# The output product of a Mamba-2 block in three rounded passes with 512 flowing tokens, its operands split inside the loop

## The chip, the cores and the metric

The kernel runs on one NeuronCore of a Trainium2 chip. The core has five engines with a queue each: TensorE (matrix products into PSUM), VectorE, ScalarE, GpSimd and SyncE (here only the issuer of transfers). They meet through semaphores. The metric is device time of one execution in microseconds (us), the median of several runs. A profiled execution, which has a time of its own, stands beside it; its trace is what the numbers below are read from.

## The reference

The program is a two-layer decoder block on `x` of 4 sequences x 256 tokens x 256 features in float32. The part that the change touches is the first of its operations, a Mamba-2 block with 64 heads of 64 channels (4096 inner channels):

```python
proj = hidden_states @ in_proj_w
gate = proj[..., :D_INNER]
...
yh = (Y_diag + Y_off).reshape(b, l, H, P) + D_param[None, None, :, None] * x
yr = yh.reshape(b, l, D_INNER)
hidden = yr * jax.nn.silu(gate)
var = jnp.mean(hidden * hidden, axis=-1, keepdims=True)
hidden = hidden * lax.rsqrt(var + EPS) * norm_w
return hidden @ out_proj_w
```

Its last line, a product of 1024 tokens x 4096 channels with 4096 x 256 weights, is the output product. A layer norm of the sum with `x` follows, then a cross attention, a feed-forward, a bidirectional Mamba, a rotary attention and an expert network, all of them untouched here.

## The kernel before

`mamba2_setup` loads weights and makes tables that all steps need: the projections for B, C and dt, their convolution, and, on ScalarE, the scaling of the output weights. `m2_wo` (32 tiles of 128 channels x 256 outputs) is multiplied in place by the norm weight of each channel (`scale_out`, L893 to L896, 32 instructions, spread between ScalarE's other work).

`mamba2_heads` is the loop. A step g handles 128 channels (two heads) of one half of the tokens (512 tokens, two sequences). There are 64 steps, 32 channel tiles for the first half and 32 for the second, and a 65th that only finishes. Most of them run in two hardware loops with two steps per turn; steps 0 to 2, 31 to 38 and 63 are written out. The order on each engine is that of its `step` function, and engines wait by semaphores alone:

- **TensorE** (`step`, L1229): the projection of x in three passes of rounded parts (`w_high`, `w_low` against `x_high`, `x_low`, 512 columns) into `ps_x`; the heads' product `ps_y` of step g-1 from `G` and `xdt`; decay exponents `ps_diff` (`diffs`); the projection of the gate; the output product of step g-2 (`output`, L1188), four float32 products of 256 columns, with 128 tokens of `hidden` as the stationary operand and the weights flowing, so that `ps_out` is by token; `diffs` of the next step; the turn of `xs` into `ps_turn`.
- **ScalarE** (L1141): exponentials into `G` for the first sequence, evacuation of `ps_x` with the last tap into `conv` (L1160), the rounded part `w_high` of the next step's weights, the square of `hidden` of step g-2, exponentials for the second sequence, tanh of x (L1167), tanh of the gate (L1171).
- **VectorE** (L1292): three taps of the convolution (L1310) with the skip term in `ps_y` (L1321) after the first, `xs` (L1327), `hidden` of step g-1 (`hide_previous`, L1300), `gate` (L1334), `xdt` (L1342).
- **GpSimd** (L1102): `G` times `m2_cb` for the first sequence (L1108), `w_low` of the next step (L1097), `G` for the second sequence, the sum of squares of step g-2 (L1091).
- **SyncE** loads one weight tile of 256 KB per step.

`hidden`, `G`, `xs` and `gate` have two slots, q and 1-q. `ps_out` collects over 32 steps, is opened and closed by products with zeros, and is copied to `out_raw` at step 33 (`CLOSE`). Step 34 (`SUM`) sums the squares and makes the reciprocal root `rms_inv`; step 35 (`ADD`) adds `out_raw` times `rms_inv` to `x_tok` (L1370, four instructions of 128 x 256); step 36 (`NORM`) takes statistics. The second half ends at step 64 with the same adds straight from `ps_out`, while TensorE runs twelve products with zeros (L1288). The next part begins behind a barrier of all engines.

## Time and profile before

| | |
|---|---|
| median of 3 runs | 1491.2 us (1490.83 to 1491.75) |
| profiled execution | 1490.43 us, of which 1488.7 us span |
| TensorE busy | 1388.7 us, 93% |
| VectorE busy | 1079.9 us, 73% |
| ScalarE busy | 977.7 us, 66% |
| GpSimd busy | 785.1 us, 53% |
| output product (L1193), TensorE | 121.0 us busy in 512 passes, 379 ns each |
| G times m2_cb (L1108), GpSimd | 233.6 us in 128, 1825 ns each; 75.0 idle before, for ScalarE |
| taps (L1310), VectorE | 143.0 us in 192; 105.0 idle before, for ScalarE |
| scaling of the output weights (L895), ScalarE | 32 instructions, 498 ns in the middle |

The profile's page gives busy time, share of the span and count per engine, and then the costliest groups of instructions with the idle time of the engine just before them and who ended it. Durations of neighbours on one engine overlap by some hundredths of a microsecond, so a sum along an engine goes by starts. A float32 product stands as two passes in a trace. Setup lies from the start to 46 us, the head loop from there to 557 us. The clock granted to TensorE is 1.00 in the table when it is the full 2.4 GHz and 0.50 at 1.2 GHz; it is 0.970 in the mean of the span.

### The profile page before, as it was taken

To read this page: it belongs to the slowest core of one execution; us is meant where nothing else is said; L and a number is where in the kernel's file an instruction comes from. 1 tells how busy PE (TensorE), PEld (TensorE's weight loads), DVE (VectorE), ACT (ScalarE), POOL (GpSimd) and SP (SyncE) were. 2 spreads that over 40 slices of the span, in tenths; PEclk is the share of its full clock that TensorE was granted. 3 is DMA by queue.
4 is the path that set the end of the run, shared out by engine and by line. 5 is a ranking of instruction groups with operands and counts; after the bars stand their busy time and mean duration, and the time that the engine had idled before them with its cause. 6 is when DMAs were issued, how large, how long until landed. Compare 5 with 4: busy or idle time off the path is not lost. (4 is left out here: it accounts for less than half of the span.)

```text
span 1488.7 us, 23639 instructions
## 1 busy us (share of the span) xinstructions
PE 1388.7 (93%) x7384; PEld 910.5 (61%) x7384; DVE 1079.9 (73%) x1735; ACT 977.7 (66%) x2075; POOL 785.1 (53%) x629
## 2 busy tenths in 40 slices
PE   6799999999999997987999999999998999999974
PEld 2577777887787774534555535554557655566553
DVE  4576666777766668587999988899986666565536
ACT  6677777767777752498988957998962354544421
POOL 5578787877887764105988920798983000000011
PEclk9899999999999999998999999999999999999985
DMA  7111011111111002001000000300002000000001
GB/s 271 35 36 35 31 33 35 36 36 29 35 35 35 28 7 71 1 0 64 1 1 1 1 0 8 123 1 1 1 12 84 20 1 1 1 1 1 1 1 35
DMA packets 19629, 42.75 MB, mean 29 GB/s; under 512 B 4604, under 2 KB 7876, under 8 KB 18788
## 3 DMA queue, kind: packets, MB, share of 16 engines
q1 hardware_dynamic: 19556, 41.83, 8.6%
q8 instruction: 39, 0.64, 0.2%
q14 instruction: 34, 0.28, 0.1%
HBM read 40.58 MB, written 1.05 MB: 28 GB/s over the span
## 5 line engine op out<-in xcount | busy, mean ns | idle before, releaser
L1108 POOL TENSOR_TENSOR m2h_G<-m2h_G,m_cb 128x768 f32<-128x768 f32 x128 | 233.6, 1825 | 75.1 <-ACT m2h_G L1150 75.0
L1310 DVE SCALAR_TENSOR_TENSOR m2h_conv<-m2h_ps_x,m_vec,m2h_conv 128x506 f32<-128x506 f32 (+2 forms) x192 | 143.0, 745 | 113.4 <-ACT m2h_conv L1160 105.0
L1150 ACT ACTIVATE m2h_G<-m2h_ps_diff,m_minus_cum_tok 128x256 f32<-128x256 f32 (+1 forms) x512 | 173.8, 423 | 30.3 <-PE m2h_ps_diff L1226 29.9
L1981 POOL TENSOR_TENSOR fmr_state<-fmr_state,fmr_c_row 128x512 f32<-128x512 f32 x128 | 159.5, 1275 | 26.9 <-DVE fmr_state L2042 26.9
L1981 POOL TENSOR_TENSOR bmr_state<-bmr_state,bmr_c_row 128x512 f32<-128x512 f32 x128 | 159.8, 1277 | 22.8 <-DVE bmr_state L2042 22.8
L117 POOL TENSOR_SCALAR ran_ln_var_eps<-ran_ln_mean_var 128x2 f32<-128x2 f32 x4 | 1.0, 255 | 284.9 <-DVE ran_ln_mean_var L110 284.9
L2101 PE MATMUL fmr_ps_y<-fmr_state,ident 128*128 128x512 f32 x256 | 127.4, 598 | 0.2
L2101 PE MATMUL bmr_ps_y<-bmr_state,ident 128*128 128x512 f32 x256 | 126.7, 595 | 0.2
L1193 PE MATMUL m2h_ps_out<-m_wo,m2h_hidden 128*128 (+1 forms) x512 | 121.0, 379 | 0.1
L2042 DVE TENSOR_TENSOR_SCAN fmr_state<-fmr_decay,fmr_ps_inp 128x512 f32<-128x512 f32 x96 | 110.2, 1199 | 12.3 <-PE fmr_ps_inp L2089 8.7
L2042 DVE TENSOR_TENSOR_SCAN bmr_state<-bmr_decay,bmr_ps_inp 128x512 f32<-128x512 f32 x96 | 110.3, 1200 | 9.6 <-PE bmr_ps_inp L2089 6.2
L2726 ACT ACTIVATE late<-rah_ps_t 128x512 f32<-128x512 f32 x64 | 38.3, 598 | 113.3 <-PE rah_ps_t L2637 112.9
L1193 PEld LDWEIGHTS m2h_ps_out<-m_wo,m2h_hidden 128*128 128x128 f32 x512 | 96.7, 189 | 15.7 <-DVE m2h_hidden L1300 0.5
L1253 PE MATMUL m2h_ps_y<-m2h_G,m2h_xdt 128*64 128x256 f32 (+1 forms) x1024 | 100.6, 335 | 1.2 <-DVE m2h_xdt L1342 1.2
L1253 PEld LDWEIGHTS m2h_ps_y<-m2h_G,m2h_xdt 128*64 128x64 f32 x1024 | 74.1, 136 | 35.2 <-issue 23.7
L1097 POOL TENSOR_TENSOR m2h_w_low<-m_w,m2h_w_high 128x512 fp32r<-128x512 f32 x64 | 82.8, 1293 | 24.2 <-ACT m2h_w_high L1132 24.0
L2771 DVE TENSOR_REDUCE rah_minus_max<-rah_ps_s 128x2 f32<-128x512 f32 x64 | 41.1, 684 | 74.8 <-PE rah_ps_s L2626 74.8
L1160 ACT ACTIVATE m2h_conv<-m2h_ps_x,m_vec 128x512 f32<-128x512 f32 x64 | 49.8, 778 | 59.6 <-PE m2h_ps_x L1239 59.6
L2001 ACT ACTIVATE fmr_decay<-bm_dt,bm_A 128x510 f32<-128x510 f32 x128 | 84.9, 711 | 3.0 <-DVE fmr_state L2042 3.0
L2001 ACT ACTIVATE bmr_decay<-bm_dt,bm_A 128x510 f32<-128x510 f32 x128 | 84.7, 710 | 2.2 <-DVE bmr_state L2042 2.2
L1091 POOL TENSOR_TENSOR m2h_squares<-m2h_squares,m2h_square 128x512 f32<-128x512 f32 x62 | 79.5, 1283 | 3.4 <-ACT m2h_square L1137 3.4
L1327 DVE SCALAR_TENSOR_TENSOR m2h_xs<-m2h_ps_x,m2h_conv 128x512 f32<-128x512 f32 x64 | 44.3, 692 | 42.7 <-ACT m2h_ps_x L1167 42.7
(386 smaller groups left out, 3539.7 us busy)
## 6 DMA issues: line engine op xcount, KB each, us to landing
...
```

What stands on the lines that cost most here:

```text
L1091: pool.tensor_tensor(squares[:, :], squares[:, :], square[:, :], ALU.add).then_inc(square_added, 1)
L1097: pool.tensor_tensor(w_parts[1][:, q, :], w[:, q, :], w_parts[0][:, q, :], ALU.subtract).then_inc(w_split, 1)
L1108: pool.tensor_tensor(G[:, q, b, :, :], G[:, q, b, :, :], chip.m2_cb[:, 2 * half + b, :].unsqueeze(1).to_broadcast([P, 2, M2_BLOCKS]), ALU. ...
L1150: e = act.activation(G[:, q, b, h, lo:hi], ps_diff[:, n % 2, lo:hi], ACT.Exp, bias=chip.m2_minus_cum_tok[:, 4 * half + 2 * b + j, h, bass. ...
L1160: act.activation(conv[:, q, :, :].rearrange("p b t -> p (b t)"), ps_x[:, :], ACT.Identity, scale=vec[:, 3:4], bias=vec[:, 4:5]).then_inc(x ...
L1193: m = pe.matmul(ps_out[:, t // 2, t % 2, :], hidden[:, q, t * P:(t + 1) * P], wo, start=False, stop=False)
L1253: m = pe.matmul(ps_y[h * M2_P:(h + 1) * M2_P, b * SEQ + j * P:(b + 1) * SEQ], xdt[:, 2 * b + j, h, :], G[:, 1 - q, b, h, lo:hi], start=(j ...
L1310: m = dve.scalar_tensor_tensor(out=out, in0=ps_x[:, :].rearrange("p (b t) -> p b t", b=2)[:, :, 0:SEQ - back], scalar=chip.m2_vec[:, bass. ...
L1981: pool.tensor_tensor(state[:, j, :], state[:, j, :], c_row[:, S % 2, :], ALU.mult).then_inc(read_ready, 1)
L2001: act.activation(by_batch(decay[:, n % RING, :])[:, :, rest], by_batch(dt[:, c, tokens(S)])[:, :, rest], ACT.Exp, scale=A[:, S % BM_DS, c: ...
L2042: dve.tensor_tensor_scan(order(state[:, j, :]), order(decay[:, n % RING, :]), order(inp), 0.0, ALU.mult, ALU.add).then_inc(state_ready, 1)
L2101: pe.matmul(ps_y[:, c, :], chip.ident[:, :], state[:, j, :], start=False, stop=(S % BM_DS == LAST)).then_inc(added, 1)
```

## The change

The output product is turned round and split. The weights become the stationary operand and 512 tokens of `hidden` flow, so `ps_out` is by feature (2 x 128 features x 512 tokens). It runs in three passes per 128 features with operands rounded for TensorE: high x high, high weights x low hidden, low weights x high hidden. Both splits are made in every step: ScalarE rounds `hidden`, scaled by the norm weight (`round_hidden`), and the weight tile (`round_wo`); VectorE subtracts for the low parts (`split_out`). The scaling in setup is gone. `hide_previous` now waits for `round_hidden` in place of the output product. At each half's end the sums are copied to `out_raw` and turned by TensorE (`turn_out`), in steps 35 (`ADD`) and 36 (`ADD_2`) for the first half, two token tiles each, and after the last step for the second. `NORM` moves to step 37, and steps 37 and 38 of the second half are now written out.

```diff
-                act.wait_ge(wo_loaded, 16)
-
-                def scale_out(tiles):
-                    for ct in tiles:
-                        act.activation(chip.m2_wo[:, ct, :], chip.m2_wo[:, ct, :], ACT.Copy,
-                                       scale=chip.m2_nw[:, ct:ct + 1]).then_inc(wo_scaled, 1)
...
+        CLOSE, SUM, ADD, ADD_2, NORM = range(M2_CT + 1, M2_CT + 6)
...
+                def round_hidden(n, q, half):
+
+                    act.wait_ge(hidden_ready, n + 1)
+                    wait_if_positive(act, out_made, n - 1)
+                    act.activation(hidden_parts[0][:, q, :], hidden[:, q, :], ACT.Copy,
+                                   scale=chip.m2_nw[:, bass.ds(n - M2_CT * half, 1)]).then_inc(hidden_high_ready, 1)
+
+                def round_wo(n, q, half):
+                    wait_if_positive(act, out_made, n - 1)
+                    wo = chip.m2_wo[:, bass.ds(n - M2_CT * half, 1), :].rearrange("p a d -> p (a d)")
+                    act.activation(wo_parts[0][:, q, :], wo, ACT.Copy).then_inc(wo_high_ready, 1)
...
                         exps(0)
+                        finish_two_back(g, q, lambda n, slot: round_hidden(n, slot, half_two_back(g, prev)))
                         act.wait_ge(x_made, g + 1)
...
+                    if not is_step(g, 0):
+                        round_wo(g - 1, 1 - q, prev)
...
-                    pe.wait_ge(hidden_ready, n + 1)
-                    wo = chip.m2_wo[:, bass.ds(n - M2_CT * half, 1), :].rearrange("p a d -> p (a d)")
-                    for t in range(4):
-                        m = pe.matmul(ps_out[:, t // 2, t % 2, :], hidden[:, q, t * P:(t + 1) * P], wo,
-                                      start=False, stop=False)
+                    pe.wait_ge(hidden_low_ready, n + 1)
+                    pe.wait_ge(wo_low_ready, n + 1)
+                    for k in range(KD):
+                        for wo_part, hidden_part in ((0, 0), (0, 1), (1, 0)):
+                            m = pe.matmul(ps_out[:, k, :], wo_parts[wo_part][:, q, k * P:(k + 1) * P],
+                                          hidden_parts[hidden_part][:, q, :], start=False, stop=False)
...
+                def turn_out(ts, bank, done):
+
+                    pe.wait_ge(out_kept, KD * done)
+                    for t in ts:
+                        for k in range(KD):
+                            at = t % 2 * D + k * P
+                            m = pe.transpose(bank[:, at:at + P], out_raw[:, k, t * P:(t + 1) * P], chip.ident[:, :])
+                    m.then_inc(out_turned, 1)
...
+                    if is_step(g, ADD, ADD_2):
+                        pe.wait_ge(xdt_ready, g)
+                        turn_out((0, 1) if g == ADD else (2, 3), ps_turn, 1)
...
+                        if is_step(g, ADD, ADD_2):
+                            pe.wait_ge(out_read, 2 if g == ADD else 4)
...
-                for _ in range(12):
-                    pe.matmul(ps_g[:, :], zeros[:, 0:P], zeros[:, :], start=True, stop=True)
+                turn_out((0, 1), ps_x, 2)
+                turn_out((2, 3), ps_g, 2)
+                keep_busy()
...
+                def add_out(half, ts, bank):
+
+                    dve.wait_ge(out_turned, 2 * half + ts[0] // 2 + 1)
+                    for t in ts:
+                        x = chip.x_tok[:, 4 * half + t, :]
+                        dve.scalar_tensor_tensor(out=x, in0=bank[:, t % 2 * D:(t % 2 + 1) * D], scalar=rms_inv[:, t:t + 1],
+                                                 in1=x, op0=ALU.mult, op1=ALU.add).then_inc(out_read, 1)
...
-                        wait_if_positive(dve, out_made, g - 2)
+                        wait_if_positive(dve, hidden_high_ready, g - 2)
...
+                    def split_out(n, slot, half_n):
+
+                        tile = n - M2_CT * half_n
+                        dve.wait_ge(wo_high_ready, n + 1)
+                        wait_if_positive(dve, out_made, n - 1)
+                        wo = chip.m2_wo[:, bass.ds(tile, 1), :].rearrange("p a d -> p (a d)")
+                        dve.tensor_tensor(wo_parts[1][:, slot, :], wo, wo_parts[0][:, slot, :], ALU.subtract).then_inc(wo_low_ready, 1)
+                        dve.wait_ge(hidden_high_ready, n + 1)
+                        dve.scalar_tensor_tensor(out=hidden_parts[1][:, slot, :], in0=hidden[:, slot, :],
+                                                 scalar=chip.m2_nw[:, bass.ds(tile, 1)], in1=hidden_parts[0][:, slot, :],
+                                                 op0=ALU.mult, op1=ALU.subtract).then_inc(hidden_low_ready, 1)
...
+                    finish_two_back(g, q, lambda n, slot: split_out(n, slot, half_two_back(g, prev)))
                     if half is not None:
                         dve.wait_ge(x_evac, g + 1)
                     add_tap(0)
```

On VectorE, from the last instruction of one step of the loop to the second tap of the next, before; ISA and REGISTER_ALU rows are address code, and the waits are those of the instruction:

```order
L1342 TENSOR_TENSOR m2h_xdt<-m2h_ps_turn,m_dt_tok 128x512
L1316 REGISTER_ALU
L1310 ISA [waits m2h_x_evac]
L1310 SCALAR_TENSOR_TENSOR m2h_conv<-m2h_ps_x,m_vec,m2h_conv 128x2x253
L1321 REGISTER_ALU [waits m2h_y_made]
L1321 SCALAR_TENSOR_TENSOR m2h_ps_y<-m2h_xs,m_d,m2h_ps_y 128x512
```

and now:

```order
L1410 TENSOR_TENSOR m2h_xdt<-m2h_ps_turn,m_dt_tok 128x512
L1359 ISA [waits m2h_out_made,m2h_wo_high_ready]
L1359 TENSOR_TENSOR m2h_wo_low<-m_wo,m2h_wo_high 128x256
L1361 REGISTER_ALU [waits m2h_hidden_high_ready]
L1361 SCALAR_TENSOR_TENSOR m2h_hidden_low<-m2h_hidden,m_nw,m2h_hidden_high 128x512
L1380 REGISTER_ALU
L1373 ISA [waits m2h_x_evac]
L1373 SCALAR_TENSOR_TENSOR m2h_conv<-m2h_ps_x,m_vec,m2h_conv 128x2x253
```

The two subtractions stand between `xdt` and the first tap, the second of them behind a wait for ScalarE.

On ScalarE, from the tanh of x of one step of the loop to the first exponentials of the next, before:

```order
L1167 ACTIVATE m2h_ps_x<-m2h_conv 128x512 [waits m2h_conv_ready]
L1171 ACTIVATE m2h_tanh_g<-m2h_ps_g 128x512 [waits m2h_gate_ready,m2h_g_made]
L1148 ISA [waits m2h_y_made]
L1150 REGISTER_ALU [waits m2h_diff_made]
L1150 ACTIVATE m2h_G<-m2h_ps_diff,m_minus_cum_tok 128x256
```

and now:

```order
L1179 ACTIVATE m2h_ps_x<-m2h_conv 128x512 [waits m2h_conv_ready]
L1183 ACTIVATE m2h_tanh_g<-m2h_ps_g 128x512 [waits m2h_gate_ready,m2h_g_made]
L1148 ISA [waits m2h_out_made]
L1148 ACTIVATE m2h_wo_high<-m_wo 128x256
L1159 ISA [waits m2h_y_made]
L1161 REGISTER_ALU [waits m2h_diff_made]
L1161 ACTIVATE m2h_G<-m2h_ps_diff,m_minus_cum_tok 128x256
```

The rounding of the weights stands ahead of the exponentials that GpSimd's first product of the next step waits for; the rounding of `hidden` stands behind them (the fourth piece of the diff).

## Rows read from the trace of the kernel before

**Rows 1.** Busy us by stretch: PE, PEld, DVE, ACT, POOL; clock, DMA share, GB/s.

```profile
62.00:301.00 239.00, 237.97 (x1606) 189.29 (x1604) 164.31 (x249) 174.03 (x403) 189.60 (x124) 1.00 0.11 34
```

**Rows 2.** Timeline of ScalarE: start, us, instruction; steps 2, 33, 39, 63.

```profile
65.61 0.78 ACT L1160 ACTIVATE m2h_conv<-m2h_ps_x,m_vec 128x512 f32<-128x512 f32 x1 [1.10 <-PE m2h_ps_x L1239]
...
305.09 0.78 ACT L1160 ACTIVATE m2h_conv<-m2h_ps_x,m_vec 128x512 f32<-128x512 f32 x1 [0.69 <-PE m2h_ps_x L1239]
...
355.38 0.78 ACT L1160 ACTIVATE m2h_conv<-m2h_ps_x,m_vec 128x512 f32<-128x512 f32 x1 [1.09 <-PE m2h_ps_x L1239]
...
540.33 0.78 ACT L1160 ACTIVATE m2h_conv<-m2h_ps_x,m_vec 128x512 f32<-128x512 f32 x1 [0.69 <-PE m2h_ps_x L1239]
```

**Rows 3.** Timeline of ScalarE, one pair of ordinary steps in the loop.

```profile
96.66 0.78 ACT L1160 ACTIVATE m2h_conv<-m2h_ps_x,m_vec 128x512 f32<-128x512 f32 x1 [0.86 <-PE m2h_ps_x L1239]
...
100.58 0.60 ACT L1167 ACTIVATE m2h_ps_x<-m2h_conv 128x512 f32<-128x512 f32 x1 [0.78 <-DVE m2h_conv L1310]
101.12 0.58 ACT L1171 ACTIVATE m2h_tanh_g<-m2h_ps_g 128x512 f32<-128x512 f32 x1
102.10 1.36 ACT L1150 ACTIVATE m2h_G<-m2h_ps_diff,m_minus_cum_tok 128x256 f32<-128x256 f32 x4 [0.40 <-PE m2h_ps_diff L1226]
104.50 0.78 ACT L1160 ACTIVATE m2h_conv<-m2h_ps_x,m_vec 128x512 f32<-128x512 f32 x1 [1.04 <-PE m2h_ps_x L1239]
```

**Rows 4.** Timeline of VectorE in the same steps.

```profile
97.59 0.75 DVE L1310 SCALAR_TENSOR_TENSOR m2h_conv<-m2h_ps_x,m_vec,m2h_conv 128x506 f32<-128x506 f32 x1 [1.55 <-ACT m2h_conv L1160]
...
101.21 0.69 DVE L1327 SCALAR_TENSOR_TENSOR m2h_xs<-m2h_ps_x,m2h_conv 128x512 f32<-128x512 f32 x1 [0.67 <-ACT m2h_ps_x L1167]
...
103.01 0.68 DVE L1342 TENSOR_TENSOR m2h_xdt<-m2h_ps_turn,m_dt_tok 128x512 f32<-128x512 f32 x1
```

**Rows 5.** Timelines of TensorE and of GpSimd in the same steps.

```profile
102.09 0.60 PE L1279 MATMUL m2h_ps_turn<-ident,m2h_xs 128*128 128x128 f32 x4
...
98.03 1.29 POOL L1097 TENSOR_TENSOR m2h_w_low<-m_w,m2h_w_high 128x512 fp32r<-128x512 f32 x1 [0.32 <-ACT m2h_w_high L1132]
...
103.53 1.83 POOL L1108 TENSOR_TENSOR m2h_G<-m2h_G,m_cb 128x768 f32<-128x768 f32 x1 [0.61 <-ACT m2h_G L1150]
```

**Rows 6.** Timeline of TensorE: last projections and output product of a step.

```profile
300.32 0.39 PE L1239 MATMUL m2h_ps_g<-m_x_low,m2h_w_high 128*128 128x512 f32 x1
...
300.55 0.39 PE L1239 MATMUL m2h_ps_g<-m_x_high,m2h_w_low 128*128 128x512 f32 x1
...
300.78 1.89 PE L1193 MATMUL m2h_ps_out<-m_wo,m2h_hidden 128*128 128x256 f32 x8
...
302.50 0.22 PE L1221 MATMUL m2h_ps_diff<-m_cum_parts,sel 96*128 96x128 bf16 x1
```

**Rows 7.** Line 1370 (ns min/median/max), then timelines of VectorE and GpSimd.

```profile
L1370 DVE SCALAR_TENSOR_TENSOR x_tok<-m2h_out_raw,m2h_rms_inv,x_tok x4: 472/990/2049, 329.0 to 332.8; 128x256 f32<-128x256 f32 x4
L1370 DVE SCALAR_TENSOR_TENSOR x_tok<-m2h_ps_out,m2h_rms_inv,x_tok x4: 474/474/483, 555.4 to 556.6; 128x256 f32<-128x256 f32 x4
...
328.96 0.48 DVE L1370 SCALAR_TENSOR_TENSOR x_tok<-m2h_out_raw,m2h_rms_inv,x_tok 128x256 f32<-128x256 f32 x1
...
329.35 3.48 DVE L1370 SCALAR_TENSOR_TENSOR x_tok<-m2h_out_raw,m2h_rms_inv,x_tok 128x256 f32<-128x256 f32 x2
...
329.13 1.99 POOL L1108 TENSOR_TENSOR m2h_G<-m2h_G,m_cb 128x768 f32<-128x768 f32 x1 [0.68 <-ACT m2h_G L1150]
331.11 1.44 POOL L1097 TENSOR_TENSOR m2h_w_low<-m_w,m2h_w_high 128x512 fp32r<-128x512 f32 x1
```

**Rows 8.** Timelines of ScalarE and of VectorE in the setup.

```profile
24.83 2.51 ACT L895 ACTIVATE m_wo<-m_wo,m_nw 128x256 f32<-128x256 f32 x6 [1.92 <-DMA m_wo<-in_m_wo]
...
32.49 0.58 ACT L909 ACTIVATE late<-m2s_ps_dt 128x512 f32<-128x512 f32 x1
...
38.10 1.22 DVE L959 SCALAR_TENSOR_TENSOR m2s_tanh<-m2s_tanh,m2s_conv 128x1024 f32<-128x1024 f32 x1 [3.49 <-ACT m2s_tanh L905]
39.24 1.22 DVE L966 TENSOR_TENSOR m2s_rest<-m2s_cum,m2s_high 128x1024 f32<-128x1024 f32 x1
```

More of the change, by code:

```diff
@@ L993, in mamba2_heads @@
         w_parts = [sb(n, [P, 2, M2_W], F32R) for n in ("w_high", "w_low")]
-        out_raw = sb("out_raw", [P, 4, D])
+        wo_parts = [sb(n, [P, 2, D], F32R) for n in ("wo_high", "wo_low")]
+        hidden_parts = [sb(n, [P, 2, HALF_TOK], F32R) for n in ("hidden_high", "hidden_low")]
+        out_raw = sb("out_raw", [P, KD, HALF_TOK])
         conv = sb("conv", [P, 2, 2, SEQ])
@@ L1345, in step @@
                     if is_step(g, CLOSE):
-                        dve.wait_ge(out_closed, 1)
-                        for t in range(2):
-                            dve.tensor_copy(out_raw[:, 2 * t:2 * t + 2, :], ps_out[:, t, :, :]).then_inc(out_kept, 1)
+                        keep_out(1)
                     if is_step(g, NORM):
```

69 lines of the change are left out of this document (40 added, 29 removed).

## The prediction

> **What bounds the kernel now.** The change touches the 64 steps of one part, the head loop. I looked first at the table of busy time by stretch: over a long stretch of steps TensorE is busy 237.97 of 239.00 us, at full granted clock [rows 1]. That invites the thought that TensorE alone sets the period. One instruction per step, ScalarE's evacuation of ps_x (`m2h_conv`, L1160), gives that period by its starts: from step 2 to 33 there are 31 periods in 239.48 us, from 39 to 63 24 in 184.95 [rows 2], so 55 ordinary periods at 424.43/55 = 7.717 us, and 50.29 us for the six around the turn of the halves (33 to 39).
>
> Then I followed one step through the timelines of the other engines, because a busy bound says nothing about the chain beside it. The tanh of x starts at 100.58, xs at 101.21 for 0.69, so xs is there at 101.90; TensorE turns it from 102.09 [rows 3 to 5]. With 0.05 for the semaphore (an estimate; xs itself starts 0.03 after the tanh's end) the turn could have begun at 101.95. So the chain evacuate, three taps with the skip term among them, tanh, xs, turn, project has only some 0.14 us of slack a step. VectorE's idle time (1.55 us ahead of tap 0 [rows 4]) and ScalarE's (1.04 ahead of the evacuation [rows 3]) lie before the new x is there; behind it the chain is nearly as long as TensorE's work.
>
> **The change part by part.** I write t for the start of the tanh of x in a step, and count from it.
>
> 1. TensorE's output product takes 1.72 us (first matmul 300.78, next group 302.50); afterwards six rounded matmuls of 512 columns, as in the projections, which start every 0.23 us (300.32, 300.55) [rows 6], 1.37. TensorE sheds 0.35 us a step, of which the chain would let 0.14 through.
>
> 2. ScalarE gets a rounding of hidden (512 elements) between the first exponentials and the evacuation, taken at 0.6 (its tanhs of that size take 0.60 and 0.58 [rows 3]); the 1.04 of idle time there holds it. And a rounding of the weight tile (256), 0.40: six of that shape take 2.51 us in setup [rows 8], (2.51 - 0.08)/6 with the overlap of 0.08 by which one starts before the last has ended. This one stands ahead of the next exponentials and delays them.
>
> 3. VectorE gets two subtractions a step, `wo_low` (256 elements) and `hidden_low` (512), ahead of tap 0. Alone they would take 0.47 (the same size in [rows 7]) and, with 1.22 for 1024 elements [rows 8] and so some 0.97 ns an element, 0.72. That is 1.19, and fits into the 1.55.
>
> But both read two operands from SBUF, and GpSimd is multiplying G then. VectorE's other instructions of an ordinary step read at most one there. The exception is in step 35, four adds that read `out_raw` and `x_tok`; their rows decide my forecast. The same add from ps_out takes 474 ns at the end; in step 35 the four range from 472 to 2049. The first runs from 328.96 to 329.44; G starts at 329.13 and takes 1.99 instead of 1.83, to 331.12. The second starts at 329.35 and ends at 331.40, 0.28 after G, the time of 256 elements. The third waits for GpSimd's `w_low`, which asked at 331.11 and ends at 332.55: second and third end at 329.35 + 3.48 = 332.83 [rows 7]. Each waits for the whole of the other's instruction.
> The Trainium skill ("SBUF — State Buffer", section "Who interferes with whom") has this as a rule: a VectorE instruction with two SBUF inputs and a GpSimd instruction that reads SBUF exclude each other, and the one that starts first holds the ports to its end. It speaks against this change: with it the sum is the one below, without it the fourth case's, 47 us less; the rows of step 35 agree with it.
>
> So who asks first? ScalarE: tanh of the gate at t+0.54, over to the next at t+1.04 (0.58 less the overlap), weight rounding to t+1.44, four exponentials, 1.36, to t+2.80, G 0.07 later (102.10, 103.53 [rows 3, 5]) at t+2.87. VectorE: xs at t+0.63, then hidden, gate and xdt at 0.60 each (101.21 to 103.01 for the three starts [rows 4]), `wo_low` at t+3.03. G is first by 0.16. It ends at t+4.70, `wo_low` at t+4.98. `hidden_low` is next in VectorE's queue, dispatched at t+4.91. GpSimd's `w_low` competes: it starts 1.37 after the evacuation (96.66, 98.03 [rows 3, 5]), and that comes 3.92 after t (100.58, 104.50 [rows 3]), less the 0.14 that TensorE no longer costs and less 0.15 in every other step (this period, 7.84, holds a loop's end; with a mean of 7.72 the other of each pair is that much shorter): t+5.00 at the soonest. I take it that `hidden_low` goes first. It ends 0.53 after `wo_low`, t+5.51; tap 0 starts 0.07 sooner, and the next tanh 2.99 after tap 0 (97.59, 100.58 [rows 3, 4]). The period is 5.44 + 2.99 = **8.43 us**, 0.71 over the 7.717. Over 55 periods: **+39.2**.
>
> 4. The six periods at the turn. VectorE copies ps_out as before. In steps 35 and 36 TensorE turns the sums and waits for two adds from PSUM, so the turn of x comes 2.0 later (hidden, gate 1.2, two adds 0.85); the evacuated x would be there some 1.2 before tap 0 can start, so 0.8 shows, twice. The statistics in step 37 push `wo_low` behind G's end by some 1.3. 6 x 8.43 + 1.6 + 1.3 = 53.5 against 50.3: **+3.2**.
>
> 5. The end of the part. Two pairs of subtractions and hidden's last rounding stand ahead of the last product: 1.2 for the first pair, 0.6 and 0.7 for the last, less 0.7 for two shorter products, +1.8. Copies to SBUF and eight transposes run beside the root of the mean squares and put another 1.0 in front of the same four adds: **+2.8**, bounds 1 and 5. The zero matmuls, two runs of six for one of twelve, lie beside VectorE.
>
> 6. Setup. 32 scalings leave ScalarE. VectorE waits 3.49 us for its second tanh (38.10), which stands behind scalings; ScalarE is free for it from the end of the copy, 32.49 + 0.58 [rows 8], so that whole wait goes: **-3.5**. The chain runs on from there to the setup's end. Bounds: nothing, if a transfer is late next, and -6.
>
> The sum is 39.2 + 3.2 + 2.8 - 3.5 = +41.7 on the profiled execution's 1490.43: 1532.1. The median of the runs is 0.8 above that execution: **1533 us**.
>
> **The rivals.**
> *The weight half slips in first.* Only 0.16 us decides between G and `wo_low`, and ScalarE's address code could take that. Then `wo_low` ends at t+3.50, G 1.68 after it (331.12 less 329.44 [rows 7]), `hidden_low` at t+5.71, and the period is 8.63: 0.20 x 61 = 12 more, **1545**.
> *GpSimd slips in between the two.* `w_low` before `hidden_low` costs 1.15 a step (332.55 less 331.40 [rows 7]): in every other step, the ones without a loop's end, +35, **1568**; in all, +70, **1603**. For it: step 35. Against it: there it asked 0.22 before the third add's dispatch, here some 0.1 after.
> *The step is not blocked.* VectorE's work then fits in and the chain sets the period: -0.14 x 55 = -7.7, with +3.2, +2.8 and -3.5: **1486**. For it: these are other tensors and other moments than step 35's, nothing more.
> *TensorE alone bounds*, the chain giving way too: -0.35 x 55 = -19.3, **1474**. The 0.14 of slack speaks against it.
>
> **How the numbers follow.** Forecast 0.48, weight half first 0.12, GpSimd in between 0.25 (half of it in all steps), not blocked 0.12, TensorE alone 0.03. About 0.2%, 3 us, is what a measurement of this kernel can tell from no change. Slower by more: 0.48 + 0.12 + 0.25 = 0.85. A quarter of the fourth case (1482 to 1491) lies within it: 0.03; faster 0.12. The range, from 1518 (a period of 8.2) to 1605, leaves out the last two cases, 0.15, and the edges. The likeliest case by itself: 1523 to 1541.
>
> **What would show it.** Right: a period of 8.4; `wo_low` at some 1.9 us, ending 0.28 after G; `hidden_low` at 0.6 to 0.7; `w_low` at 1.7 instead of 1.29; TensorE waiting near 1 us a step for xs; the setup over 3.5 sooner. `hidden_low` at 1.7 and a period of 9.6 show the third case, both subtractions at their short times the fourth. The sum is wrong if GpSimd's instruction holds the ports for a part of its time only, or if the order at t+2.9 or t+4.9 is the other.

## The result: 2.8% slower, and the profile after

The changed kernel takes 1533.1 us (median of 4 runs, 1532.2 to 1536.0) against 1491.2 for the kernel before (median of 4, 1490.8 to 1491.8). The ratio is 1.028, its 95% interval 1.027 to 1.030. The profiled execution took 1533.58 us, with 1531.8 of span: 43.1 us more than the 1490.43 that the prediction started from.

I cut both traces at the same instructions. The evacuation of the x of a step is L1160 before [rows 2] and L1172 after; the next part begins with its first turn (L223, at 558.28 before).

| stretch | before | after | difference | predicted |
|---|---|---|---|---|
| start to first evacuation (setup) | 51.80 | 46.69 | -5.1 | -3.5 |
| steps 0 to 2 | 13.81 | 13.81 | 0 | 0 |
| 55 ordinary periods | 424.43 | 464.09 | +39.7 | +39.2 |
| six periods at the turn of the halves | 50.29 | 54.56 | +4.3 | +3.2 |
| evacuation of step 63 to the next part | 17.95 | 22.26 | +4.3 | +2.8 |
| the rest | 930.4 | 930.4 | 0 | 0 |
| sum | 1488.7 | 1531.8 | +43.1 | +41.7 |

That the untouched rest is 930.4 us in both is in part chance: in eleven of the twelve experiments below it took 927.0 to 930.9 in the profile, and 936.5 in the twelfth (setup_alone).

The marks of the changed kernel (timelines of ScalarE and TensorE: start, us, instruction, idle time before it and who ended it), first those of steps 0, 2, 33, 39 and 63, then the next part's first instruction:

```profile
46.69 0.78 ACT L1172 ACTIVATE m2h_conv<-m2h_ps_x,m_vec 128x512 f32<-128x512 f32 x1 [1.74 <-PE m2h_ps_x L1263]
60.50 0.78 ACT L1172 ACTIVATE m2h_conv<-m2h_ps_x,m_vec 128x512 f32<-128x512 f32 x1 [0.18 <-PE m2h_ps_x L1263]
321.36 0.78 ACT L1172 ACTIVATE m2h_conv<-m2h_ps_x,m_vec 128x512 f32<-128x512 f32 x1 [0.18 <-PE m2h_ps_x L1263]
375.92 0.78 ACT L1172 ACTIVATE m2h_conv<-m2h_ps_x,m_vec 128x512 f32<-128x512 f32 x1 [0.39 <-PE m2h_ps_x L1263]
579.15 0.78 ACT L1172 ACTIVATE m2h_conv<-m2h_ps_x,m_vec 128x512 f32<-128x512 f32 x1 [0.18 <-PE m2h_ps_x L1263]
601.41 0.63 PE L223 MATMUL md_ps_turned<-ident,x_tok 128*128 128x128 f32 x4 [1.28 <-PEq L50]
```

(321.36 - 60.50 + 579.15 - 375.92) / 55 = 8.44 us, where the kernel before has 7.717. TensorE is no longer full. This is the row of busy time for the stretch 62:301, which answers to [rows 1] (columns as there), and under it the groups of the page and of the tile views that bear on VectorE, GpSimd and TensorE's wait (busy and mean ns, or min/median/max ns):

```profile
62.00:301.00 239.00, 216.31 (x1418) 160.25 (x1417) 216.03 (x285) 181.28 (x425) 183.48 (x114) 1.00 0.10 31
L1359 DVE TENSOR_TENSOR m2h_wo_low<-m_wo,m2h_wo_high x64: 398/1826/1839, 60.1 to 591.7; 128x256 fp32r<-128x256 f32 x64
L1361 DVE SCALAR_TENSOR_TENSOR m2h_hidden_low<-m2h_hidden,m_nw,m2h_hidden_high x64: 737/740/2345, 61.8 to 592.5; 128x512 fp32r<-128x512 f32 x64
L1096 POOL TENSOR_TENSOR m2h_w_low<-m_w,m2h_w_high 128x512 fp32r<-128x512 f32 x64 | 99.4, 1553 | 36.6 <-ACT m2h_w_high L1131 36.6
L1307 PE MATMUL m2h_ps_turn<-ident,m2h_xs 128*128 128x128 f32 x256 | 41.8, 286 | 54.7 <-DVE m2h_xs L1391 50.5
```

TensorE is busy 216.31 of 239.00 us, where it was 237.97, and its turn of x has waited 50.5 us in all for VectorE's `xs`. `wo_low`, 256 elements, takes 1.83 us in the median and 0.40 at the least. `hidden_low` takes its own 0.74 in nearly every step. The next rows are one ordinary step, the timeline of all engines thinned to what the prediction spoke of. It answers to [rows 3 to 5]; t, the start of the tanh of x, is 158.04.

```profile
158.04 0.60 ACT L1179 ACTIVATE m2h_ps_x<-m2h_conv 128x512 f32<-128x512 f32 x1 [1.47 <-DVE m2h_conv L1373]
159.06 0.41 ACT L1148 ACTIVATE m2h_wo_high<-m_wo 128x256 fp32r x1
...
159.36 1.34 ACT L1161 ACTIVATE m2h_G<-m2h_ps_diff,m_minus_cum_tok 128x256 f32<-128x256 f32 x4
...
160.48 0.68 DVE L1410 TENSOR_TENSOR m2h_xdt<-m2h_ps_turn,m_dt_tok 128x512 f32<-128x512 f32 x1
160.78 1.84 POOL L1107 TENSOR_TENSOR m2h_G<-m2h_G,m_cb 128x768 f32<-128x768 f32 x1 [1.05 <-ACT m2h_G L1161]
161.08 1.82 DVE L1359 TENSOR_TENSOR m2h_wo_low<-m_wo,m2h_wo_high 128x256 fp32r<-128x256 f32 x1
161.71 0.78 ACT L1172 ACTIVATE m2h_conv<-m2h_ps_x,m_vec 128x512 f32<-128x512 f32 x1 [0.39 <-PE m2h_ps_x L1263]
...
162.83 0.74 DVE L1361 SCALAR_TENSOR_TENSOR m2h_hidden_low<-m2h_hidden,m_nw,m2h_hidden_high 128x512 fp32r<-128x512 f32 x1
163.09 1.63 POOL L1096 TENSOR_TENSOR m2h_w_low<-m_w,m2h_w_high 128x512 fp32r<-128x512 f32 x1 [0.47 <-ACT m2h_w_high L1131]
163.49 0.73 DVE L1373 SCALAR_TENSOR_TENSOR m2h_conv<-m2h_ps_x,m_vec,m2h_conv 128x506 f32<-128x506 f32 x1
...
166.46 0.60 ACT L1179 ACTIVATE m2h_ps_x<-m2h_conv 128x512 f32<-128x512 f32 x1 [1.61 <-DVE m2h_conv L1373]
...
167.84 0.65 PE L1307 MATMUL m2h_ps_turn<-ident,m2h_xs 128*128 128x128 f32 x4 [0.86 <-DVE m2h_xs L1391]
```

G starts at t+2.74 and `wo_low` at t+3.04. G ends at 162.62; `wo_low` ends at 162.90, 0.28 later. `hidden_low` follows, 0.74, and tap 0 starts at t+5.45. The evacuated x was there at 162.49, a whole microsecond sooner. From tap 0 to the next tanh it is 2.97, and TensorE, with its shorter product done, idles 0.86 us until `xs` is there.

### The profile page after: what moved, and what is told of

It is laid out like the page before. It is cut to its first block and busy times, and to the rows that moved or that the text cites. A ratio compares the mean times of both kernels' runs of the same rounds, so it can differ in the third digit from the quotient of the medians.

```text
span 1531.8 us, 23903 instructions
## 1 busy us (share of the span) xinstructions
PE 1385.4 (90%) x7272; PEld 880.4 (57%) x7272; DVE 1220.8 (80%) x1865; ACT 1016.6 (66%) x2171; POOL 803.5 (52%) x629
## 5 line engine op out<-in xcount | busy, mean ns | idle before, releaser
L1096 POOL TENSOR_TENSOR m2h_w_low<-m_w,m2h_w_high 128x512 fp32r<-128x512 f32 x64 | 99.4, 1553 | 36.6 <-ACT m2h_w_high L1131 36.6
L1359 DVE TENSOR_TENSOR m2h_wo_low<-m_wo,m2h_wo_high 128x256 fp32r<-128x256 f32 x64 | 108.7, 1698 | 0.0
L1179 ACT ACTIVATE m2h_ps_x<-m2h_conv 128x512 f32<-128x512 f32 x64 | 38.5, 602 | 95.8 <-DVE m2h_conv L1373 95.8
L1307 PE MATMUL m2h_ps_turn<-ident,m2h_xs 128*128 128x128 f32 x256 | 41.8, 286 | 54.7 <-DVE m2h_xs L1391 50.5
```

The source lines that it names most:

```text
L1096: pool.tensor_tensor(w_parts[1][:, q, :], w[:, q, :], w_parts[0][:, q, :], ALU.subtract).then_inc(w_split, 1)
L1359: dve.tensor_tensor(wo_parts[1][:, slot, :], wo, wo_parts[0][:, slot, :], ALU.subtract).then_inc(wo_low_ready, 1)
```

## Experiments

What had to be told apart: does the step grow because VectorE waits for GpSimd's instruction when it reads two operands from SBUF (the theory), or because VectorE and ScalarE have more to do, or because TensorE's order has changed? And what bounds the step once the block is gone? Each ratio below is against the kernel before, run beside it on the same chip.

### The same instructions, one operand from PSUM

```diff
-dve.tensor_tensor(wo_parts[1][:, slot, :], wo, wo_parts[0][:, slot, :], ALU.subtract)
+dve.tensor_tensor(wo_parts[1][:, slot, :], ps_turn[:, 0:D], wo_parts[0][:, slot, :], ALU.subtract)
...
-dve.scalar_tensor_tensor(out=hidden_parts[1][:, slot, :], in0=hidden[:, slot, :],
+dve.scalar_tensor_tensor(out=hidden_parts[1][:, slot, :], in0=ps_turn[:, :],
```

> The changed kernel, but in both of VectorE's subtractions the first operand comes from ps_turn (PSUM) instead of from m2_wo and hidden (SBUF). The low parts hold wrong numbers, so this kernel leaves out part of the output product; every other instruction, size and wait stands as before. Theory (each instruction of VectorE with two SBUF operands waits for the whole of GpSimd's): wo_low takes 0.40 us and hidden_low 0.74, G stays 1.83, tap 0 waits for the evacuated x again, and the chain tanh, xs, turn, project, evacuate, taps sets the period at some 7.6 instead of 8.43. Sum on the 1490.4 of the kernel before: setup -5.1, 55 periods -0.14 each (-7.7), turn of the halves +3, tail +3: 1484 us (1480 to 1491). Rival (VectorE's and ScalarE's added work lengthens the step, whatever the operands): the period stays at 8.4 and the time at 1533.

Measured: **1484.6 us**, ratio 0.995 (0.993 to 0.996). Tile views of this kernel:

```profile
L1358 DVE TENSOR_TENSOR m2h_wo_low<-m2h_ps_turn,m2h_wo_high x64: 397/415/418, 61.7 to 545.9; 128x256 fp32r<-128x256 f32 x64
L1360 DVE SCALAR_TENSOR_TENSOR m2h_hidden_low<-m2h_ps_turn,m_nw,m2h_hidden_high x64: 735/751/752, 62.0 to 546.8; 128x512 fp32r<-128x512 f32 x64
```

Both instructions are there 64 times, at 0.42 and 0.75 us in the middle, and none takes longer. The period is 7.64 in the first half and 7.69 in the second. ScalarE's two roundings, VectorE's two subtractions and TensorE's new product are all still in, so they are hidden. So the 48.5 us between this kernel and the changed one come from where the other operand lay.

### Only the weight half from PSUM

The first of the two edits alone.

> The changed kernel, but only wo_low reads ps_turn (PSUM) in place of m2_wo; hidden_low still reads two operands from SBUF. It leaves out part of the output product. Theory (the whole of G is waited for): hidden_low is dispatched 3.4 us after the tanh of x starts, G ends at 4.58, hidden_low ends its own 0.65 after that at 5.2 and shows at some 1.8 us; tap 0 starts 0.25 to 0.3 sooner than in the changed kernel, the period is 8.15, and the time 1533.5 - 0.28 x 59 = 1517 us. Rival (the two engines share a bandwidth, so that VectorE creeps on at 256 elements in 1.74 us while G runs): some 170 of the 512 elements are done when G ends, hidden_low shows at 1.6 and ends 0.4 after G, period 7.95, 1505 us. Second rival (w_low of GpSimd now gets in ahead of hidden_low): a period of 9.3 or more, above 1580.

Measured: **1507.2 us**, ratio 1.011 (1.009 to 1.012), period 8.02 in both halves. Timeline of this kernel, VectorE and GpSimd, one step with t at 153.71:

```profile
156.46 1.83 POOL L1107 TENSOR_TENSOR m2h_G<-m2h_G,m_cb 128x768 f32<-128x768 f32 x1 [0.65 <-ACT m2h_G L1161]
156.74 0.41 DVE L1358 TENSOR_TENSOR m2h_wo_low<-m2h_ps_turn,m2h_wo_high 128x256 fp32r<-128x256 f32 x1
157.12 1.71 DVE L1360 SCALAR_TENSOR_TENSOR m2h_hidden_low<-m2h_hidden,m_nw,m2h_hidden_high 128x512 fp32r<-128x512 f32 x1
```

G ends at 158.29 and `hidden_low` at 158.83, 0.54 later. The changed kernel's `wo_low` ended 0.28 after G. So 256 elements more take 0.26 more, about 1 ns for each: all 512 elements were still to be done when G ended, and none had crept through. Creeping would have shown as 0.4. The time was nearer to the rival's 1505 than to my 1517, but `hidden_low` took 1.71 us and not the rival's 1.6, and ended 0.54 after G and not 0.4. I had put 0.65 behind G's end. Alone `hidden_low` takes 0.75, so some 0.2 of it passes during the wait; that this is its start-up is my reading, not shown.

### A wait that makes it faster

```diff
 pool.wait_ge(exp_ready, g * 4 + 2 * b + 2)
+if not b:
+    finish_two_back(g, q, lambda n, slot: pool.wait_ge(hidden_low_ready, n + 1))
 pool.tensor_tensor(G[:, q, b, :, :], G[:, q, b, :, :],
```

> The changed kernel with one wait added: GpSimd's first G of a step waits until hidden_low is done. Everything is computed. Theory (ports are held by whoever starts first, for the whole instruction): the two subtractions run at 0.40 and 0.74 while GpSimd stands still, G starts some 1.4 later than now, at 4.2 after the tanh of x, and is hidden since the product y needs only the second G of the step, well over 1 us before that becomes late; GpSimd's four instructions, 6.23 us, still fit a period of 7.6. Chain bound again: 1484 us (1480 to 1492), 49 less than the changed kernel, by adding a wait. Rival (GpSimd becomes the bound, as it has 6.23 of work and now stands idle for 1.2 and its semaphores): a period of 7.8 to 8.0, 1497 to 1508. Rival (no exclusion): an added wait can't help, 1533 or more.

Measured: **1486.5 us**, ratio 0.997 (0.996 to 0.998). Timeline of this kernel:

```profile
153.58 0.42 DVE L1361 TENSOR_TENSOR m2h_wo_low<-m_wo,m2h_wo_high 128x256 fp32r<-128x256 f32 x1
153.96 0.75 DVE L1363 SCALAR_TENSOR_TENSOR m2h_hidden_low<-m2h_hidden,m_nw,m2h_hidden_high 128x512 fp32r<-128x512 f32 x1
154.86 1.83 POOL L1109 TENSOR_TENSOR m2h_G<-m2h_G,m_cb 128x768 f32<-128x768 f32 x1 [1.59 <-DVE m2h_hidden_low L1363]
155.14 0.74 DVE L1375 SCALAR_TENSOR_TENSOR m2h_conv<-m2h_ps_x,m_vec,m2h_conv 128x506 f32<-128x506 f32 x1 [0.43 <-ACT m2h_conv L1174]
```

GpSimd stands idle (1.59 us ahead of this G), the two subtractions run at their own 0.42 and 0.75, and tap 0 waits 0.43 for the evacuation again. One added wait takes 47 us off the changed kernel, with nothing of its work left out. It lets VectorE's short instructions go first, since VectorE's delay shows, and makes GpSimd's wait, which has time: the second G of the step, last in that queue, ends at 159.73, and TensorE starts the product that reads it at 161.65.

### The exclusion is by instruction

GpSimd's first G of a step as two instructions of 384 elements:

```diff
+for h in range(2):
+    m = pool.tensor_tensor(G[:, q, b, h, :], G[:, q, b, h, :], chip.m2_cb[:, 2 * half + b, :], ALU.mult)
```

> The changed kernel, but GpSimd makes the first G of a step with two instructions of 384 elements in place of one of 768. Everything is computed. Theory (the exclusion is for one instruction, and who has asked gets in when it ends): the first half runs 0.94 from 2.74 after the tanh of x, wo_low ends 0.28 after it, the second half, which asked at 3.68, goes next to 4.9, hidden_low ends 0.54 after that at 5.44: wo_low shows at 0.95, hidden_low at 1.5, the period is 8.35 and the time 1529 us. Rival (hidden_low, next in VectorE's queue, gets in ahead of the second half, since that is late by GpSimd's own start): both are done at 4.6, the chain sets the period at 7.65: 1487. Rival (the exclusion is not by instruction but by who works on what tensor): wo_low waits for the second half too, no change, 1534.

Measured: **1525.7 us**, ratio 1.023 (1.021 to 1.025). Timeline of this kernel, one step:

```profile
160.02 2.17 POOL L1113 TENSOR_TENSOR m2h_G<-m2h_G,m_cb 128x384 f32<-128x384 f32 x2 [0.98 <-ACT m2h_G L1166]
160.31 1.01 DVE L1364 TENSOR_TENSOR m2h_wo_low<-m_wo,m2h_wo_high 128x256 fp32r<-128x256 f32 x1
161.24 1.50 DVE L1366 SCALAR_TENSOR_TENSOR m2h_hidden_low<-m2h_hidden,m_nw,m2h_hidden_high 128x512 fp32r<-128x512 f32 x1
162.66 0.73 DVE L1378 SCALAR_TENSOR_TENSOR m2h_conv<-m2h_ps_x,m_vec,m2h_conv 128x506 f32<-128x506 f32 x1
```

`wo_low` took 1.01 and `hidden_low` 1.50, as expected for one wait behind each half; the period was 8.35 and 8.32. In this step the one that has waited goes when the other ends, and an instruction is blocked for the length of one instruction, not of a whole G. The block still costs nearly as much, since now both subtractions wait.

### The weight half, asked for sooner

`wo_low` between `hidden` and the gate in VectorE's order, the rest as in the changed kernel.

> The changed kernel with wo_low moved in VectorE's order: from behind xdt (where it asks 0.3 us after G has started) to between hidden and the gate, 1.85 after the tanh of x starts, where wo_high has been ready since 1.4, GpSimd's squares have ended at 1.7 and G comes at 2.74. Everything is computed. Theory: wo_low takes 0.40 there, hidden_low alone waits for G, as in psum_weight: 1.7 us, ending 0.54 after G, period 8.02, setup and ends as there: 1507 us (1504 to 1511), a little over half of what the change had cost in the loop. Rival (the weight half isn't at fault at all, hidden_low would wait as long either way): 1533. Rival (hidden_low slips in before G starts, since wo_low no longer stands ahead of it): it can't, as hidden_high is ready only at 3.28.

Measured: **1524.3 us**, ratio 1.022 (1.021 to 1.024). A miss: 17 us above the forecast. Timeline of this kernel, GpSimd and VectorE, t at 156.83:

```profile
158.11 1.29 POOL L1090 TENSOR_TENSOR m2h_squares<-m2h_squares,m2h_square 128x512 f32<-128x512 f32 x1
158.67 1.01 DVE L1359 TENSOR_TENSOR m2h_wo_low<-m_wo,m2h_wo_high 128x256 fp32r<-128x256 f32 x1
159.61 1.83 POOL L1107 TENSOR_TENSOR m2h_G<-m2h_G,m_cb 128x768 f32<-128x768 f32 x1 [0.21 <-ACT m2h_G L1161]
160.80 1.19 DVE L1365 SCALAR_TENSOR_TENSOR m2h_hidden_low<-m2h_hidden,m_nw,m2h_hidden_high 128x512 fp32r<-128x512 f32 x1
```

I had taken the time at which the squares end from the changed kernel (t+1.7). Here the second G comes later, the squares with it, and `wo_low` waits for them instead: they end at 159.40, `wo_low` at 159.68, again 0.28 later. And this wait stands ahead of the gate and `xdt`, so that those move back by 0.6 too. `hidden_low` ended 0.55 after G, as expected, but it was also late to start (1.19 us and not the 1.7 forecast). The heads' product waits for `xdt`, the skip term for that product, and from tap 0 to the next tanh it is 3.07 here and 3.20 in the next step, where it was 2.97. The forecast did hold in a few steps: in steps 2, 3 and 40, right behind the start and the turn of the halves, `wo_low` took 0.42 or 0.41 and from tanh to tanh it was 7.9 to 8.0. A few steps later it waited for the squares. GpSimd's four instructions take 6.23 us of each step, so an idle moment of GpSimd that VectorE can count on is hard to find; in g_waits a wait made one.

### Which part sets the period when nothing blocks

The skip term is moved from between the taps to behind them, in three kernels, in each of which it is the only further edit:

```diff
 add_tap(0)
-if has_prev:
-    ... (skip term: ps_y plus xs times D)
 add_tap(1)
 add_tap(2)
+if has_prev:
+    ... (skip term: ps_y plus xs times D)
```

> The kernel before with VectorE's skip term moved from between tap 0 and tap 1 to after tap 2, and nothing else. Everything is computed. Theory (in the kernel before TensorE's work of 7.7 a step is the bound and the chain has 0.14 of slack): a shorter chain changes nothing, period 7.70 to 7.717, 1491 us within 2. Rival (the chain was the bound and TensorE's full busy share an effect of modelled ends): the period falls by 0.1 to 0.4, 1467 to 1485.

> The changed kernel with VectorE's skip term moved to after tap 2, as in waits_skip, but without the wait of G: VectorE is still blocked. Everything is computed. Theory (the period is the stretch from the tanh of x to the end of hidden_low, 5.45 to tap 0's start, and from there to the next tanh, 2.97; the first is set by G and stays, the second loses 0.66 less 0.25): 5.45 + 2.56 = 8.01, so 1533.5 - 61 x 0.41 = 1508 us. Rival (the wait of one engine for the other grows as the period shrinks, since w_low then asks sooner after G and gets in ahead of hidden_low): 9.2 in some steps, 1520 to 1580. Rival (the block is not on the chain): TensorE's bound as in waits_skip, 1464.

> g_waits with one more edit: VectorE's skip term (ps_y plus xs times D) moves from between tap 0 and tap 1 to after tap 2, where VectorE stands idle for 0.67 us until the tanh of x is there. Everything is computed. Theory (in g_waits the period of 7.65 is the chain tanh, xs, turn, project, evacuate, taps, with TensorE's own work at 7.717 - 0.35 = 7.37): the chain loses the skip's 0.66 less 0.15 to 0.3 for two taps in a row, TensorE becomes the bound at 7.37 to 7.4, 61 x 0.27 = 16 less: 1470 us (1467 to 1476). Rival (the chain isn't what bounds g_waits, but GpSimd's queue, whose squares end just before the next wo_low): the same time as g_waits, 1486. Rival (xs is delayed by the skip behind the tanh): slower than g_waits, 1490 or more.

| kernel | period without, first/second half | with | time without | with (ratio, interval) |
|---|---|---|---|---|
| before | 7.725 / 7.706 | 7.660 / 7.651 | 1491.2 | 1485.3 (0.996, 0.994 to 0.997) |
| changed | 8.415 / 8.468 | 7.985 / 8.011 | 1533.1 | 1504.1 (1.009, 1.008 to 1.011) |
| g_waits | 7.646 / 7.709 | 7.325 / 7.358 | 1486.5 | **1464.2** (0.982, 0.980 to 0.983) |

The changed kernel behaves as a chain "G's end, two subtractions, taps, tanh": 0.43 less a period in the first half and 0.46 in the second, 0.41 expected. In g_waits the same edit brings 0.32 to 0.35, and then TensorE is the bound; the row of busy time of waits_skip says so, PE first (228.00 of 228.00 us):

```profile
62.00:290.00 228.00, 228.00 (x1556) 176.98 (x1555) 209.75 (x312) 203.22 (x469) 190.93 (x126) 1.00 0.12 36
```

The kernel before surprised me. I had expected nothing there and it gained 5.7 us, 3.3 of them in the 55 periods at 0.06 each: the chain took some part in its period too, beside a TensorE busy for 237.97 of 239.00 us. The row of before_skip for the same stretch:

```profile
62.00:301.00 239.00, 238.64 (x1620) 191.43 (x1620) 171.66 (x252) 174.99 (x408) 191.91 (x125) 1.00 0.12 35
```

TensorE's idle time falls by 0.67 us in 31 steps, 0.02 a step. The other 0.04 of the gain lies in time that the profile shows as busy.

waits_skip beats both kernels: 26.8 us under the kernel before and 68.9 under the changed one. It shows what the three rounded passes are worth once the chain beside TensorE is short enough, 7.34 against 7.66 (before_skip): 0.32 a step. With the skip term in its old place the same passes brought 0.04, 7.673 in g_waits against 7.717.

### VectorE without an instruction of two SBUF operands

GpSimd makes `wo_low`; `hidden` goes into `ps_g` behind the gate, and the rounding, `hidden_low` and the square read it there:

```diff
-dve.tensor_tensor(hidden[:, 1 - q, :], ps_y[:, :], gate[:, 1 - q, :], ALU.mult)
+dve.tensor_tensor(ps_g[:, :], ps_y[:, :], gate[:, 1 - q, :], ALU.mult)
...
+pool.tensor_tensor(wo_parts[1][:, slot, :], wo, wo_parts[0][:, slot, :], ALU.subtract)
```

> A version with the change's product in which VectorE has no instruction with two SBUF operands in an ordinary step: GpSimd makes wo_low (after its addition of squares), and hidden is written into ps_g after the gate, so that the rounding, hidden_low and the square read it from PSUM; the square goes ahead of the rounding of the next weights, and the gate's projection waits for the readers. Everything is computed. Theory: VectorE's hidden_low takes 0.75 and lies in its idle time, GpSimd has 6.23 + 0.65 = 6.9 in a period of 7.65, the chain bounds as in psum_both: 1485 us (1481 to 1492). Rival (the readers of ps_g end after 5.5 from the tanh of x, where the gate's projection starts, and TensorE waits for them every step, 0.1 to 0.3): 1491 to 1502. Rival (GpSimd is the bound with its semaphores): period 7.8, 1494.

Measured: **1485.6 us**, ratio 0.997 (0.995 to 0.998), period 7.66 and 7.70. With the skip term moved as well:

> no_ports with the skip term moved to after tap 2. Everything is computed. Theory: without any waiting at the ports and with a shorter chain TensorE's own work bounds, at 7.34 as in waits_skip: 1464 us (1461 to 1468). Rival (here GpSimd has 0.65 more work, 6.9 in 7.34, and its queue is in order; or the gate's projection waits for the readers of ps_g, which now fall closer): 7.4 to 7.6, 1468 to 1482.

Measured: **1465.4 us**, ratio 0.982 (0.981 to 0.984), period 7.36 and 7.35. So two ways out of the block, by order and by operand, end at nearly the same times, without and with the skip term moved. That speaks for the bounds being the chain's and TensorE's (busy for 227.99 of 228.00 us in noports_skip), and not some property of either edit.

### The setup alone

The kernel before without the 32 scalings; ScalarE makes a scaled copy of `hidden` in each step, which the float32 product reads:

```diff
-scale_out(range(0, 6))
...
+act.activation(scaled[:, q, :], hidden[:, q, :], ACT.Copy, scale=chip.m2_nw[...])
```

> The kernel before with only one part of the change: the 32 scalings of the output weights leave the setup, and ScalarE makes a scaled copy of hidden in every step (512 elements, after the first exponentials, where hidden is rounded in the changed kernel); the product stays in fp32 with 128 flowing tokens. Everything is computed. Theory: the first evacuation of the head loop comes 5.1 us sooner, as in the changed kernel (3.5 of VectorE's wait for the second tanh and some 1.7 by a faster product of C and B, for which TensorE's clock is granted higher), and the copy, 0.6 to 0.75, lies in ScalarE's idle 1.04 a step: periods as before, 7.717, the end of the part at most 0.7 later: 1490.4 - 5.1 + 0.5 = 1486 us. Rival (the 1.7 came by chance of that execution): 1487.5. Rival (ScalarE's copy is not hidden but delays the evacuation, by 0.1 a step): 1492.

Measured: **1487.2 us**, ratio 0.997 (0.996 to 0.998). The first evacuation comes at 46.37, 5.4 sooner; the 64 periods are those of the kernel before (7.731, 7.707), so the copy is hidden. The end of the part costs 0.8. The profiled execution, though, took 1492.04 us, the longest of its seven (from 1484.95): its untouched rest took 936.5 us where the kernel before has 930.4. In the first 20 us of the next part the granted clock was 0.66 there, between its two levels of 1.2 and 2.4 GHz in the mean, and 1.00 in the kernel before. What set the clock there stays open. The median lies nearer to the rival's 1487.5 than to the 1486 of the theory, and with executions spread over 7 us this run doesn't tell the two apart. The profiles below speak for the rival: some 1.7 of the setup's gain comes in some profiles only.

The size of the setup's gain was not the same in all profiles: the first evacuation came at 46.4 in this one and at 48.4 in g_waits, though both have the same setup. It goes with the length of the product of C and B. Timelines of TensorE in the changed kernel, psum_weight and g_waits:

```profile
35.90 2.88 PE L861 MATMUL m2s_ps_bc<-m2s_tanh 128*128 128x256 f32 x16 [1.38 <-DVE m2s_tanh L949]
```

```profile
35.91 4.56 PE L861 MATMUL m2s_ps_bc<-m2s_tanh 128*128 128x256 f32 x16 [2.12 <-DVE m2s_tanh L949]
```

```profile
35.92 5.49 PE L861 MATMUL m2s_ps_bc<-m2s_tanh 128*128 128x256 f32 x16 [2.76 <-DVE m2s_tanh L949]
```

In the twelve profiles without the scalings it starts at 35.90 to 35.92 and takes 2.88 us where TensorE had idled up to 1.8 before it (seven times), 4.56 after 2.0 to 2.1 (twice) and 5.49 after 2.5 to 2.8 (three times). In the two kernels with the scalings it took 5.49 (before) and 4.91 (before_skip), both after 5.10. Rows of busy time from 36 to 42 us (granted clock third from the end) of g_waits and of the changed kernel:

```profile
36.00:42.00 6.00, 5.41 (x16) 4.39 (x16) 4.17 (x6) 0.56 (x1) 0.00 (x0) 0.53 0.14 33
36.00:42.00 6.00, 2.80 (x17) 2.41 (x18) 4.15 (x6) 2.04 (x2) 0.53 (x1) 0.91 0.14 33
```

It was near the level of 1.2 GHz in the one and near that of 2.4 GHz in the other. How long TensorE idles there depends on when the sum over the factors ends (31.3 to 32.7), which is ahead of it. As a test, five small products ahead of it, in waits_skip:

```diff
 turn(1, cum)
+pe.wait_ge(conv_ready, 2)
+pe.wait_ge(tables, 8)
+for _ in range(5):
+    pe.matmul(ps_bc[:, 0, 0, :], chip.m2_ident[0:96, :], chip.sel[:, 0:4, :].rearrange("p a m -> p (a m)"),
```

> waits_skip with five zero-value matmuls of 512 columns (bf16, 96 rows) in the setup, ahead of the product of C and B (L861), once the convolutions are done; their results are overwritten. Everything is computed. In the seven traces at hand that product starts at 35.90 to 35.92 in all kernels without the scalings, but takes 2.88 us where TensorE had stood idle for 1.3 to 1.8 before it, 4.56 after 2.0 to 2.1, and 5.49 after 2.75, with the granted clock at half there. The idle time depends on when the factors' transfer lands. Theory (the clock's fall is why the setup's gain came out at 3.5 in some executions and 5.4 in others): with 1.15 us of matmuls ahead the product takes 2.88 in the profile whatever the transfer does, the first evacuation comes at 46.2 to 46.7, and the median is 0 to 1.5 us under waits_skip's 1464.2. Rival (the length follows from something in the data or the transfers, not from TensorE's idle time): 4.5 to 5.5 still shows up. Rival (the matmuls push the product back): it starts at 36.3 or later.

Measured: **1464.6 us**, ratio 0.982 (0.981 to 0.983), no different from waits_skip. The product took 2.88 after 0.60 of idle time and the first evacuation came at 46.21. But waits_skip's own profile has 2.88 and 46.23, so this run doesn't decide: the profile agrees with the theory and the time shows no gain. The link between idle time and length stands on the twelve profiles side by side, not on an edit. It also isn't all: in waits_skip the six products of the first projection, behind it, still took 0.63 each, in noports_skip 0.39 to 0.40, and the first evacuation came at 46.23 in the one and 45.15 in the other; the granted clock from 42 to 47 us was 0.67 and 1.00. What sets it there stays open.

## Where the prediction was right, and where not

**The mechanism that carried it held.** The period was forecast at 8.43 and is 8.44 over the 55 (+39.7 against +39.2). Its parts: G at t+2.87, measured 2.74; `wo_low` asking at t+3.03, measured 3.04, so that G was first by 0.30, not 0.16; `wo_low` ending 0.28 after G, measured 0.28; tap 0 at t+5.44, measured 5.45; 2.99 from there to the next tanh, measured 2.97.

Two small errors cancel in tap 0's time. G comes 0.13 sooner than forecast, since the exponentials start 0.30 after the rounding of the weights (159.06, 159.36) and not 0.40, so `wo_low` ends at t+4.86 and not 4.98. And `hidden_low`, which nothing blocks, ends 0.67 after it at its own 0.74, not 0.53: I had used the time of a blocked instruction. The agreement to 0.01 is luck; without it the error would have been 0.12 to 0.14.

psum_both and g_waits show that the block is the cause: with the operand or the order changed it goes, with all the added work still in. The Trainium skill's rule ("SBUF — State Buffer", section "Who interferes with whom"), by which the second to start is blocked for the whole instruction and does not share, agrees with psum_weight (0.54 us after G for 512 elements, 0.28 for 256) and with split_g.

**GpSimd between the two** (0.25) came up once. In step 39 `wo_low` waited for the squares, and then G, not `w_low`, got in ahead of `hidden_low`. Timelines of GpSimd and VectorE of the changed kernel:

```profile
375.21 1.28 POOL L1090 TENSOR_TENSOR m2h_squares<-m2h_squares,m2h_square 128x512 f32<-128x512 f32 x1
375.29 1.49 DVE L1359 TENSOR_TENSOR m2h_wo_low<-m_wo,m2h_wo_high 128x256 fp32r<-128x256 f32 x1
376.44 2.05 POOL L1107 TENSOR_TENSOR m2h_G<-m2h_G,m_cb 128x768 f32<-128x768 f32 x1
376.70 2.35 DVE L1361 SCALAR_TENSOR_TENSOR m2h_hidden_low<-m2h_hidden,m_nw,m2h_hidden_high 128x512 fp32r<-128x512 f32 x1
```

It cost 1.26 us over the mean period and is the only step in which `hidden_low` took over 1 us. In the step shown above it started 0.26 ahead of `w_low`, where I had given it 0.1. The weight half first (0.12) never decided an ordinary step.

**Not blocked** (0.12) would have given 1486 us; psum_both, which is that case, gave 1484.6 and g_waits 1486.5. But my slack of 0.14 a step in the chain was too large. It is 0.08 in the first half and none in the second of g_waits, and before_skip shows that the chain shared in the bound before the change. That error had no price here, since the block hid it.

**TensorE alone bounds** (0.03) is excluded for this order of work: in psum_both and g_waits, without the block, the period stayed at 7.66 and 7.67. It came down to 7.34 only with the skip term moved (waits_skip).

**Three terms were mis-sized**, by -1.6, +1.1 and +1.5. They add up to +1.0, since one has the other sign; with the +0.5 of the periods the profile came 1.4 above the sum. The median of the runs then lay 0.5 under the profiled execution, where I had added 0.8. So the nearness of 1533.1 to 1533 is luck; the +39 of the ordinary periods is not.

The setup: -3.5 predicted, -5.1 in the profile. VectorE's wait did go as worked out (its product of the second tanh starts at 34.62, 3.48 sooner than in [rows 8]), but the next product took 2.88 us instead of 5.49. I had kept that behind a bound of -6. Over the twelve profiles the term lies between -3.4 (first evacuation at 48.35) and -6.6 (45.15), so -3.5 is at one end of what this setup gives.

The six periods at the turn: +3.2 predicted, +4.3 measured. I counted two steps in which the turn of x comes late, and there are three, which is some 0.8 of the 1.1 (an estimate): VectorE idles 0.81 ahead of `xdt` behind the sum of squares as well as behind either pair of adds. Timeline of VectorE, steps 34 to 36:

```profile
337.93 0.69 DVE L1410 TENSOR_TENSOR m2h_xdt<-m2h_ps_turn,m_dt_tok 128x512 f32<-128x512 f32 x1 [0.81 <-PE m2h_ps_turn L1307]
347.90 0.69 DVE L1410 TENSOR_TENSOR m2h_xdt<-m2h_ps_turn,m_dt_tok 128x512 f32<-128x512 f32 x1 [0.81 <-PE m2h_ps_turn L1307]
358.67 0.69 DVE L1410 TENSOR_TENSOR m2h_xdt<-m2h_ps_turn,m_dt_tok 128x512 f32<-128x512 f32 x1 [0.81 <-PE m2h_ps_turn L1307]
```

The end: +2.8 predicted, +4.3 measured. Tap 0 of step 63 before the change, then timeline of all engines, steps 63 and 64, after it:

```profile
541.14 0.74 DVE L1310 SCALAR_TENSOR_TENSOR m2h_conv<-m2h_ps_x,m_vec,m2h_conv 128x506 f32<-128x506 f32 x1 [1.21 <-ACT m2h_conv L1160]
```

```profile
578.72 1.83 DVE L1359 TENSOR_TENSOR m2h_wo_low<-m_wo,m2h_wo_high 128x256 fp32r<-128x256 f32 x1
581.14 0.73 DVE L1373 SCALAR_TENSOR_TENSOR m2h_conv<-m2h_ps_x,m_vec,m2h_conv 128x506 f32<-128x506 f32 x1
...
591.78 0.72 ACT L1142 ACTIVATE m2h_hidden_high<-m2h_hidden,m_nw 128x512 fp32r<-128x512 f32 x1 [4.28 <-DVE m2h_hidden L1351]
592.54 0.75 DVE L1361 SCALAR_TENSOR_TENSOR m2h_hidden_low<-m2h_hidden,m_nw,m2h_hidden_high 128x512 fp32r<-128x512 f32 x1 [0.46 <-ACT m2h_hidden_high L1142]
594.85 0.60 PE L1216 MATMUL m2h_ps_out<-m2h_zeros 128*128 128x512 bf16 x2
```

I had counted periods up to the evacuation of step 63 and forgotten that the blocked pair of that step stands behind this mark: tap 0 came 1.99 after the evacuation instead of 0.81 before the change, 1.2 that no term held. The rest of the end cost 3.1 against 2.8: 1.0 for the first pair, 1.2 for the last `hidden`'s parts and the shorter product, 0.95 for the copies and turns ahead of the adds.
